# One attention and mixture-of-experts block on one core: transposes one tile further ahead, one reduction in place of three operations, u1 in front of the second norm's statistics

## The chip, the cores and the metric

The kernel runs on 1 core of one Trainium2 chip. The metric is the device time of one execution in microseconds (us), lower is better. The engines are TensorE (PE, matrix products), VectorE (DVE), ScalarE (ACT), GpSimd (POOL) and SyncE (SP, which issues DMAs here). Each engine works through its own program in order; the programs meet only at semaphores.

## The reference

`x` has 2 batches of 2048 tokens with 128 features. `mod` is made from a small conditioning vector.

```python
sa, ca, ga, sb, cb, gb = (mod[:, 0], mod[:, 1], mod[:, 2], mod[:, 3], mod[:, 4], mod[:, 5])
h = _layernorm(x, axis=-1) * (1 + ca) + sa
x = x + ga * _L0_attn_ref(h, ...)        # linear attention: elu(q)+1 features, 8 heads
h = _layernorm(x, axis=-1) * (1 + cb) + sb
x = x + gb * _L0_ffn_ref(h, ...)         # 8 experts, one expert for each token
# inside the attention part: msg from the heads, then
msg = msg @ Wm
x = x + _layernorm(msg, g1, b1)
mlp = relu(msg @ W1) @ W2
x = x + _layernorm(mlp, g2, b2)
# inside the expert part: probs = softmax(xt @ Wg); each expert selects its top T/E tokens,
# each token takes one expert e and its weight
out = out + gate[:, None] * (gelu(xt @ W1[e]) @ W2[e])
```

## The kernel before, in words

The 4096 tokens are 32 tiles of 128 rows, in 8 groups (g = 0 to 7) of 4 tiles. The program has three parts in time.

**Attention and the second norm** (up to about 126 us). A loop over steps s is written out by hand, the same on every engine, with each group some steps behind the one before. For group g:

- PE makes the attention output y1 in PSUM bank `pQ0` (L726) and the hidden layer m1 in `pH0`, `pH1` (L732), ACT sums the squares of y1 (L495, `sq1`), and DVE takes y1 out of `pQ0` as u1, scaled (`v_u1`, L1057). PE may overwrite `pQ0` with the next group's y1 only after that (L724). In the rows u1 is written to `scr`.
- PE makes y2 in `pQ1` (L741), ACT sums its squares (L495, `sq2`), DVE takes it out as u2 (L1062).
- POOL turns both sums of squares into 1/sqrt, `yr` (`yrs`, L271 and L272). It waits for sq1 and sq2.
- DVE adds both normalised terms to the residual (`v_x1`, L1074, eight operations, in two runs of four), and at once takes mean and variance of the new rows (`stats`, L929 and L932), still inside `v_x1`.
- POOL turns the variance into 1/sqrt, `rs` (`rs3`, L271 and L272). DVE makes `nm` from it (L1067), ACT writes the normalised rows (L512), PE transposes them (L750) and makes the router's logits (L757).

In step s, DVE runs `v_z(s)`, `nm` of group s-5, `v_x1(s-4)` with its statistics, `v_u1(s-2)`, `v_u2(s-3)`. POOL runs `qprime(s)` (L346), `rs3(s-4)`, `yrs(s-3)`, in that order. So POOL's `yrs` of a group stands behind `rs3` of the group before it.

**Routing** (126 to 174 us). DVE, ACT and PE search for each expert's threshold, rank the tokens and give each one a slot. PE sums a one-hot product into PSUM (`pG`, two parts for each slot), and DVE adds the two parts and converts the sum to the integer index `gidx` (L1247 to L1249). That sets `slots_done`.

**Experts** (174 us to the end). After `slots_done` POOL issues 28 gathers of 128 rows (L386), tile after tile, and behind them 28 scatters (L390), each of which waits for a count of finished additions (L397). Meanwhile 35 items go through PE, ACT and DVE: item i transposes a gathered tile (L871), ACT copies it out of PSUM (L588), PE multiplies by the expert's first matrix (L882), ACT applies gelu (L592), PE multiplies by the second (L891), DVE scales and adds (L1296, L1304). The last four tiles go through all experts beforehand ("dense" rows); their sums are chosen on DVE by eight operations between the first items (a copy and seven predicated copies, L1313 and L1316). SP loads each item's first matrix.

PE's order in an item is: first product of item i+1, transpose of tile i+2, second product of item i. ACT's is: gelu of item i+1, copy of tile i+2.

Of the kernel before, what the change touches and what calls it, by code (L numbers as in the profile page):

```python
# [8 lines left out]
ALU = mybir.AluOpType  # L9
ACT = mybir.ActivationFunctionType  # L10
AX = mybir.AxisListType

P = 128
B, L, D = 2, 2048, 128
# [4 lines left out]
NT = B * TB  # L19
GT = 4  # L20
G = NT // GT
# [10 lines left out]
NI = NT - GT + E - 1  # L32
# [4 lines left out]
NP = NT - GT  # L37
# [8 lines left out]
def build(nc, x, Wq, Wm, W1, W2, g1, b1, g2, b2, Wg, EW1, EW2, c, wmod, table, out):  # L46
    with ExitStack() as ctx:
        ctx.enter_context(nc.allow_low_precision(reason="sums kept in bf16 are whole numbers up to 256, which it holds exactly"))

        def sb(name, shape, dt=F32):  # L50
            return ctx.enter_context(nc.sbuf_tensor(name, shape, dt))

        def psum(name):
            return ctx.enter_context(nc.psum_tensor(name, [P, 512], F32))

        def sem(name):
            return ctx.enter_context(nc.semaphore(name))
# [60 lines left out]
        lo = sb("lo", [P, NT]); hi = sb("hi", [P, NT])  # L118
        lob = sb("lob", [P, NT], BF16); hib = sb("hib", [P, NT], BF16); count2 = sb("count2", [P, P, 2], BF16)
        val = sb("val", [P, 5, NT], BF16)  # L120
        inv = sb("inv", [P, 3, NI]); idf = sb("idf", [P, NT])
        gidx = sb("gidx", [P, NT], I32)
        flag = sb("flag", [P, NT]); wslot = sb("wslot", [P, NI])
        expf = sb("expf", [P, B, TB]); item = sb("item", [P, NT], BF16)
# [44 lines left out]
        pT, pF, pQ0, pQ1, pH0, pH1, pG, pL = (psum(n) for n in ("pT", "pF", "pQ0", "pQ1", "pH0", "pH1", "pG", "pL"))  # L169
# [13 lines left out]
        S = {n: sem(n) for n in names}  # L183
# [26 lines left out]
        def row4(r):  # L210
            return r.unsqueeze(1).to_broadcast([P, GT, D])
# [190 lines left out]
        def _(act):  # L402
# [183 lines left out]
            def a_xt(t):  # L586
                act.wait_ge(S["xt_ready"], t + 1)
                act.copy(xt[:, t, :], (pT, pF)[t % 2][:, 0:P]).then_inc(S["xt_done"], 1)  # L588

            def a_gelu(i):  # L590
                act.wait_ge(S["up_ready"], i + 1)
                act.activation(eh[:, i % 2, :], pH[i % 2][:, 0:F], ACT.Gelu).then_inc(S["eh_done"], 1)  # L592

            act.wait_ge(S["items_done"], 1)
            a_xt(0)
            a_gelu(0)
            a_xt(1)
            for i in range(NI - 1):
                a_gelu(i + 1)
                if i + 2 < NP:  # L600
                    a_xt(i + 2)


        @block.tensor
        def _(te):
# [263 lines left out]
            def p_xt(t):  # L869
                te.wait_ge(gathered[t], 16)  # L870
                te.transpose((pT, pF)[t % 2][:, 0:P], row[:, t, 0:D], ident[:, :]).then_inc(S["xt_ready"], 1)  # L871
# [3 lines left out]
            def p_up(i):  # L875
                if i % RQ == 0:
                    experts[:] = experts_of(mybir.EngineType.PE, i)
                e = experts[i % RQ]
                te.wait_ge(w_loaded[i % RW], 16 * (i // RW + 1))
                te.wait_ge(S["xt_done"], min(i + 1, NP))  # L880
                for f in range(2):
                    mm = te.matmul(pH[i % 2][:, f * P:(f + 1) * P], wcur[:, i % RW, f * P:(f + 1) * P],  # L882
                                   xt[:, bass.ds(i - e, 1), :], start=True, stop=True)
                mm.then_inc(S["up_ready"], 1)
                return e

            def p_down(i, e):
                te.wait_ge(S["eh_done"], i + 1)
                te.wait_ge(S["y_free"], i + 1)
                for f in range(2):  # L890
                    mm = te.matmul(pQ[i % 2][:, 0:D], eh[:, i % 2, f * P:(f + 1) * P], ew[:, bass.ds(e, 1), f * D:(f + 1) * D],  # L891
                                   start=(f == 0), stop=(f == 1))
                mm.then_inc(S["y_ready"], 1)
# [3 lines left out]
            def p_weights(h):  # L897
                te.wait_ge(S["ohw_ready"], h + 1)
                for t in range(h * NP // 2, (h + 1) * NP // 2):
                    mm = te.matmul(pL[:, 0:3 * NI], ohlo[:, t // 2, :, t % 2], ohw[:, t // 2, :, :, t % 2].rearrange("p v j -> p (v j)"),  # L900
                                   start=(t == 0), stop=(t == NP - 1))
                mm.then_inc(S["inv_ready"], 1)
# [2 lines left out]
            p_weights(0)  # L905
            e_now = p_up(0)
            p_xt(1)
            p_weights(1)
            for i in range(NI):
                e_next = p_up(i + 1) if i + 1 < NI else None  # L910
                if i + 2 < NP:
                    p_xt(i + 2)
                p_down(i, e_now)
                e_now = e_next

# [2 lines left out]
        def _(dve):  # L918
            n = 0

            def link(ins):
                nonlocal n
                n += 1
                ins.then_inc(S["dve"], 1)
                dve.wait_ge(S["dve"], n)

            def stats(g, ready):
                for t in range(GT):
                    last = dve.bn_stats(bn[:, g, t, :], x_sb[:, g * GT + t, :])  # L929
                link(last)  # L930
                for t in range(GT):
                    last = dve.bn_aggr(mv[:, g, t, :], bn[:, g, t, :])  # L932
                return last.then_inc(S[ready], 1)
# [78 lines left out]
            def v_ksum(b):  # L1012
                dve.wait_ge(S["feat_done"], GB * (b + 1))
                link(dve.reduce_sum(ksum[:, b:b + 1], ksp[:, b * GB:(b + 1) * GB], AX.X))
                dve.tensor_scalar(ksel[:, b, :], same16[:, 0:P:HD], ksum[:, b:b + 1], None, ALU.mult)
                dve.tensor_scalar(kdiag[:, b, :], ident[:, :], ksum[:, b:b + 1], None, ALU.mult).then_inc(S["ks_done"], 1)
# [31 lines left out]
            def v_z(g):  # L1048
                dve.wait_ge(S["den_ready"], g + 1)
                if g >= 2:  # L1050
                    dve.wait_ge(S["qp_done"], g - 1)
                link(dve.tensor_scalar(z[:, g % 2, :], pG[:, 0:GT * H], ATTN_EPS, None, ALU.add))
                dve.reciprocal(z[:, g % 2, :], z[:, g % 2, :]).then_inc(S["z_done"], 1)  # L1053

            def v_u1(g):
                dve.wait_ge(S["sq1"], g + 1)
                dve.tensor_tensor(u1[:, g % 3], pQ0[:, :].rearrange("p (t d) -> p t d", d=D), row4(rB[:, g // GB, :]),  # L1057
                                  ALU.mult).then_inc(S["u1_done"], 1)
# [6 lines left out]
            def v_xn3(g):  # L1065
                dve.wait_ge(S["rs3"], g + 1)
                dve.scalar_tensor_tensor(nm[:, g, :], mv[:, g, :, 0], -1.0, rs[:, g, :], ALU.mult, ALU.mult).then_inc(S["nm_done"], 1)  # L1067

            def v_x1(g):
                dve.wait_ge(S["yr_done"], g + 1)  # L1070
                for u, n in ((u1[:, g % 3], 0), (u2[:, g % 2], GT)):
                    for t in range(GT):
                        x1 = x_sb[:, g * GT + t, :]
                        last = dve.scalar_tensor_tensor(x1, u[:, t, :], yr[:, g % RY, n + t:n + t + 1], x1, ALU.mult, ALU.add)  # L1074
                    if n == 0:
                        link(last)
                last.then_inc(S["x1_done"], 1)
                if g == G - 1:
                    v_xn3(G - 2)
                dve.wait_ge(S["x1_done"], g + 1)  # L1080
                stats(g, "stats3")

            for s in range(G + 6):
                if s < G:
                    v_z(s)
                if s == 1:
                    v_ksum(1)
                    prep_scales()
                    v_acc(0)
                if s == 2:  # L1090
                    v_acc(1)
                if s == 3:
                    v_kvt(1)
                    v_acc(3)
                if s == 0:
                    v_acc(6)
                if 0 <= s - 5 < G and s - 5 != G - 2:
                    v_xn3(s - 5)
                if 0 <= s - 4 < G:
                    v_x1(s - 4)  # L1100
                if 0 <= s - 2 < G:
                    v_u1(s - 2)
                if 0 <= s - 3 < G:
                    v_u2(s - 3)
                if 2 <= s <= 3:
                    v_acc(2 * s - 2)
                if s == 4:
                    v_acc(G - 1)
# [135 lines left out]
            link(dve.scalar_tensor_tensor(wt[:, :], wt[:, :], 1.0 / TINY, mxf, ALU.mult, ALU.add))  # L1244
            dve.tensor_copy(val[:, 2, :], wt[:, :])
            dve.wait_ge(S["inv_ready"], 1)
            link(dve.tensor_copy(inv[:, 0:2, 0:NP], pG[:, 0:2 * NP].rearrange("p (v j) -> p v j", v=2)))  # L1247
            link(dve.tensor_tensor(idf[:, 0:NP], inv[:, 0, 0:NP], inv[:, 1, 0:NP], ALU.add))
            dve.tensor_copy(gidx[:, 0:NP], idf[:, 0:NP]).then_inc(S["slots_done"], 1)  # L1249

            dve.wait_ge(S["rbase_ready"], 2)
            link(dve.tensor_copy(endi[:, :], pH1[:, P:P + E]))
# [11 lines left out]
            for h in range(2):  # L1264
# [2 lines left out]
                for v in range(3):  # L1267
                    last = dve.tensor_tensor(ohw[:, bs, v, :, :], ohit[:, bs, :, :], pair(val[:, 2 + v, ts], NI), ALU.mult)
                last.then_inc(S["ohw_ready"], 1)
            link(dve.tensor_scalar(flag[:, 0:NP], idf[:, 0:NP], float(L), None, ALU.is_ge))  # L1270
            dve.wait_ge(S["items_done"], 1)

            def gate(t):
# [90 lines left out]
```

## Time and profile before

| what | value |
|---|---|
| median of 3 runs | 256.15 us (255.94 to 256.17) |
| the profiled execution, its own time | 255.86 us |
| its span, first to last instruction | 254.1 us |
| busy: PE, DVE, POOL, ACT | 186.3, 177.8, 131.6, 124.6 us |
| mean granted clock of TensorE | 0.88 of full speed |

The profiled execution took 255.86 us, of which 254.1 us lie between its first and its last instruction. The busy times are sums over stages with different limits, so none of them names the bound. The rows further down are read by stage. Times in rows are microseconds from the start of the span. In brackets stands how long the engine was idle before the row and what ended that; "issue" is time in which the profile shows nothing that was waited for.

### The profile page before, as it was taken

The numbers are of one execution on the slowest core, as the hardware profiler recorded it, in microseconds if no ns is written. First come the engines' busy times: TensorE is split into PE (matmuls) and PEld (weight loads), VectorE is DVE, ScalarE is ACT, GpSimd is POOL, SyncE is SP. The second block draws the span as 40 slices with busy tenths as digits, with TensorE's granted clock in tenths as the row PEclk, the third lists the DMA queues.
The fourth block names the chain that finished last, engine by engine and source line by source line (L and its number), as shares of the span: only waits on it lengthen the run. The fifth ranks groups of instructions, "written<-read, shape, count | busy, mean of one in ns | idle before, by whom it ended". The sixth has DMA issues, their size and how long they took to land.

```text
span 254.1 us, 4470 instructions
## 1 busy us (share of the span) xinstructions
PE 186.3 (73%) x1151; PEld 143.5 (56%) x1151; DVE 177.8 (70%) x659; ACT 124.6 (49%) x394; POOL 131.6 (52%) x205
## 2 busy tenths in 40 slices
PE   0688889979699778964868488989777749778500
PEld 0436658757667567664726162757666648668500
DVE  2769997999997777677188888999559843334400
ACT  2039994446469777764268677333333223333100
POOL 8746502125356643363039950004777877777771
PEclk9999999999979999895555757999999997999955
DMA  5893000000100000000005672001565566444210
GB/s 161 219 337 112 3 1 0 3 0 0 43 3 0 1 3 0 1 0 0 3 0 165 198 201 57 0 3 39 173 187 170 148 186 193 136 125 152 69 52 21
DMA packets 22009, 20.09 MB, mean 79 GB/s; under 512 B 2464, under 2 KB 19360, under 8 KB 21984
## 3 DMA queue, kind: packets, MB, share of 16 engines
q1 hardware_dynamic: 18752, 14.03, 18.9%
q0 software_dynamic: 2240, 5.51, 7.1%
q10 hardware_dynamic: 992, 0.27, 0.8%
q8 instruction: 10, 0.16, 0.2%
q14 instruction: 15, 0.12, 0.2%
HBM read 13.51 MB, written 6.29 MB: 78 GB/s over the span
## 4 chain that ended last, share of the span: by engine, by line
DVE 36%; PE 31%; POOL 11%; issue 9%; ACT 8%; DMA 2%; POOLq 1%; DVEq 0%; SPq 0%
PE pH L882 9%; DVE x_sb L1074 7%; DVE scr L1155 6%; PE pQ L795 4%; DVE bn L929 3%; ACT u L592 3%; POOL yr L272 3%; POOL out_dram L390 3%; DVE t L1026 3%; PE pQ L891 2%; PE pQ L625 2%; PE pL L757 2%; POOL rs L272 2%; DVE x_sb L1027 2%; DMA hid<-in_L_ffn_W_dram 2%
## 5 line engine op out<-in xcount | busy, mean ns | idle before, releaser
L386 POOL DMA_INDIRECT rows<-table_dram,gidx x28 | 30.3, 1083 | 32.5 <-DVE gidx L1249 24.3
L882 PE MATMUL pH<-x_sb,hid 128*128 (+1 forms) x140 | 25.0, 302 | 12.0 <-ACT x_sb L588 7.8
L390 POOL DMA_INDIRECT out_dram<-rows,gidx x28 | 27.8, 994 | 8.5 <-issue 7.0
L592 ACT ACTIVATE u<-pH 128x256 f32<-128x256 f32 x35 | 13.4, 383 | 38.4 <-PE pH L882 38.4
L1296 DVE SCALAR_TENSOR_TENSOR t<-pQ,wslot,scr 128x128 f32<-128x128 f32 x35 | 12.3, 351 | 24.6 <-PE pQ L891 24.3
L882 PEld LDWEIGHTS pH<-x_sb,hid 128*128 128x128 f32 x140 | 18.8, 195 | 17.4 <-issue 17.2
L891 PE MATMUL pQ<-ew,u 128*128 (+1 forms) x140 | 22.4, 284 | 0.3 <-DVE t L1296 0.3
L346 POOL TENSOR_TENSOR scr<-feat,z 128x512 f32<-128x512 f32 x8 | 9.6, 1201 | 23.0 <-DVE z L1053 23.0
L271 POOL TENSOR_SCALAR ve<-mv 128x4 f32<-128x4 f32 x16 | 3.4, 214 | 32.3 <-DVE mv L932 32.1
L891 PEld LDWEIGHTS pQ<-ew,u 128*128 128x128 f32 x140 | 19.1, 198 | 0.6 <-ACT u L592 0.5
L495 ACT ACTIVATE sqj<-pQ 128x128 bf16<-128x128 f32 x64 | 16.6, 273 | 5.3 <-PE pQ L741 2.6
L512 ACT ACTIVATE rows<-x_sb,nm,rs 128x128 f32<-128x128 f32 x32 | 13.2, 482 | 12.1 <-DVE nm L1067 12.0
L741 PEld LDWEIGHTS pQ<-w,hid 128*128 128x128 f32 x128 | 15.7, 194 | 5.2 <-issue 5.2
L1074 DVE SCALAR_TENSOR_TENSOR x_sb<-scr,yr,x_sb 128x128 f32<-128x128 f32 x32 | 12.2, 441 | 8.8 <-POOL yr L272 8.8
L732 PE MATMUL pH<-qT,mall 128*128 128x512 f32 x32 | 18.1, 696 | 0.0
L929 DVE BATCH_NORM_STATS2 bn<-x_sb 128x6 f32<-128x128 f32 x64 | 13.9, 279 | 5.1 <-DMA x_sb<-in_L_attn_x_dram 4.9
L272 POOL TENSOR_TENSOR rs<-ve,neghalf 128x4 f32<-128x4 f32 x16 | 16.2, 1014 | 1.3
L741 PE MATMUL pQ<-w,hid 128*128 128x128 f32 x128 | 15.7, 276 | 0.8 <-DVE u L1062 0.8
L365 POOL TENSOR_TENSOR t<-rows,cbR 128x512 f32<-128x512 f32 x7 | 8.9, 1265 | 12.6 <-DVE khi L1145 11.8
L726 PE MATMUL pQ<-mall,qT 128*128 128x128 f32 x64 | 9.3, 290 | 7.7 <-DVE scr L1057 7.7
L272 POOL TENSOR_TENSOR yr<-yv,neghalf 128x8 f32<-128x8 f32 x8 | 13.5, 1693 | 0.7
L726 PEld LDWEIGHTS pQ<-mall,qT 128*128 128x128 f32 x64 | 8.0, 197 | 9.2 <-issue 4.7
(299 smaller groups left out, 508.9 us busy)
## 6 DMA issues: line engine op xcount, KB each, us to landing
hid<-in_L_ffn_W_dram SPq DMA_DIRECT2D x35, 128.0 KB, 2.2
table_dram<-x_sb SPq DMA_DIRECT2D x9, 256.0 KB, 2.8
x_sb<-in_L_attn_x_dram SPq DMA_DIRECT2D x8, 256.0 KB, 5.9
table_dram<-rows SPq DMA_DIRECT2D x7, 256.0 KB, 2.3
ew<-in_L_ffn_W_dram SPq DMA_DIRECT2D x2, 512.0 KB, 7.9
w1d<-in_L_ffn_W_dram SPq DMA_DIRECT2D x1, 1024.0 KB, 10.7
rows<-table_dram,gidx POOLq DMA_INDIRECT x28, 3.1
out_dram<-rows,gidx POOLq DMA_INDIRECT x28
```

Of the source, the lines that this page charges most:

```text
L272: return gp.tensor_tensor(dst, tmp, neghalf[:, 0:width], ALU.pow)
L386: gp.indirect_dma_start(row[:, t, :], None, table[:, :], bass.IndirectOffsetOnAxis(gidx[:, t:t + 1], 0), bounds_check=B * L - 1, oob_is_er ...
L390: gp.indirect_dma_start(out.rearrange("b l d -> (b l) d"), bass.IndirectOffsetOnAxis(gidx[:, t:t + 1], 0), row[:, t, D:2 * D], None, bound ...
L495: last = act.activation(sqj[:, g % 2, k * GT + t, :], pQ[k][:, t * D:(t + 1) * D], ACT.Square, accum_out=ssq[:, g % RY, k * GT + t:k * GT ...
L592: act.activation(eh[:, i % 2, :], pH[i % 2][:, 0:F], ACT.Gelu).then_inc(S["eh_done"], 1)
L726: mm = te.matmul(pQ0[:, t * D:(t + 1) * D], qT[:, g % 2, t * P:(t + 1) * P], mall[:, b, 0:D], start=True, stop=True)
L732: mm = te.matmul(pH[f][:, :], mall[:, b, D + f * P:D + (f + 1) * P], qT[:, g % 2, :], start=True, stop=True)
L741: mm = te.matmul(pQ1[:, t * D:(t + 1) * D], hid[:, g % 2, f, t * P:(t + 1) * P], w2[:, f, :], start=(f == 0), stop=(f == 1))
L882: mm = te.matmul(pH[i % 2][:, f * P:(f + 1) * P], wcur[:, i % RW, f * P:(f + 1) * P], xt[:, bass.ds(i - e, 1), :], start=True, stop=True)
L891: mm = te.matmul(pQ[i % 2][:, 0:D], eh[:, i % 2, f * P:(f + 1) * P], ew[:, bass.ds(e, 1), f * D:(f + 1) * D], start=(f == 0), stop=(f == 1))
L929: last = dve.bn_stats(bn[:, g, t, :], x_sb[:, g * GT + t, :])
L1074: last = dve.scalar_tensor_tensor(x1, u[:, t, :], yr[:, g % RY, n + t:n + t + 1], x1, ALU.mult, ALU.add)
```

## The change

1. PE transposes gathered tile i+3 where it transposed tile i+2, and ACT copies tile i+3 behind the gelu of item i+1. One more transpose and copy stand ahead of the loop.
2. The copy of two PSUM parts to SBUF, their addition and the conversion to integers become one `tensor_reduce` that reads PSUM and writes `gidx`. The tile `idf` goes; `flag` is made from `gidx`.
3. The statistics of the second norm leave `v_x1` and become `v_stats3`, called behind `v_u1`.

```diff
             a_xt(0)
+            a_xt(1)
             a_gelu(0)
-            a_xt(1)
+            a_xt(2)
             for i in range(NI - 1):
                 a_gelu(i + 1)
-                if i + 2 < NP:
-                    a_xt(i + 2)
+                if i + 3 < NP:
+                    a_xt(i + 3)
...
             p_xt(1)
+            p_xt(2)
             p_weights(1)
             for i in range(NI):
                 e_next = p_up(i + 1) if i + 1 < NI else None
-                if i + 2 < NP:
-                    p_xt(i + 2)
+                if i + 3 < NP:
+                    p_xt(i + 3)
                 p_down(i, e_now)
...
                 if g == G - 1:
                     v_xn3(G - 2)
+
+            def v_stats3(g):
                 dve.wait_ge(S["x1_done"], g + 1)
                 stats(g, "stats3")
...
                 if 0 <= s - 2 < G:
                     v_u1(s - 2)
+                if 0 <= s - 4 < G:
+                    v_stats3(s - 4)
                 if 0 <= s - 3 < G:
                     v_u2(s - 3)
...
-            link(dve.tensor_copy(inv[:, 0:2, 0:NP], pG[:, 0:2 * NP].rearrange("p (v j) -> p v j", v=2)))
-            link(dve.tensor_tensor(idf[:, 0:NP], inv[:, 0, 0:NP], inv[:, 1, 0:NP], ALU.add))
-            dve.tensor_copy(gidx[:, 0:NP], idf[:, 0:NP]).then_inc(S["slots_done"], 1)
+            dve.tensor_reduce(gidx[:, 0:NP], pG[:, 0:2 * NP].rearrange("p (v j) -> p j v", v=2), AX.X, ALU.add).then_inc(S["slots_done"], 1)
...
-            link(dve.tensor_scalar(flag[:, 0:NP], idf[:, 0:NP], float(L), None, ALU.is_ge))
+            dve.wait_ge(S["slots_done"], 1)
+            link(dve.tensor_scalar(flag[:, 0:NP], gidx[:, 0:NP], float(L), None, ALU.is_ge))
```

DVE's program in one step of the second norm (s = 6), before. `x_sb<-scr` and `x_sb<-u2` are the two halves of `v_x1`, `scr<-pQ0` is u1, `u2<-pQ1` is u2:

```order
L1067 SCALAR_TENSOR_TENSOR nm<-mv,rs 128x4
L1074 SCALAR_TENSOR_TENSOR x_sb<-scr,yr,x_sb 128x128 x4
L1074 SCALAR_TENSOR_TENSOR x_sb<-u2,yr,x_sb 128x128 x4
L929 BN_STATS bn<-x_sb 128x6 x4
L932 BN_AGGR mv<-bn 128x2 x4
L1057 TENSOR_TENSOR scr<-pQ0,rB 128x512
L1062 TENSOR_TENSOR u2<-pQ1,rC 128x512
L1052 TENSOR_SCALAR z<-pG 128x32
```

The same step of the change:

```order
L1069 SCALAR_TENSOR_TENSOR nm<-mv,rs 128x4
L1076 SCALAR_TENSOR_TENSOR x_sb<-scr,yr,x_sb 128x128 x4
L1076 SCALAR_TENSOR_TENSOR x_sb<-u2,yr,x_sb 128x128 x4
L1059 TENSOR_TENSOR scr<-pQ0,rB 128x512
L931 BN_STATS bn<-x_sb 128x6 x4
L934 BN_AGGR mv<-bn 128x2 x4
L1064 TENSOR_TENSOR u2<-pQ1,rC 128x512
L1054 TENSOR_SCALAR z<-pG 128x32
```

u1 moved from behind the two rows of statistics to in front of them. This holds in six steps, s = 4 to 9, with u1 of groups 2 to 7 in front of the statistics of groups 0 to 5; in steps 10 and 11 there is no u1.

PE's program at the start of the item loop, before. L871 is a transpose, L900 the sums for the slots' weights, L882 and L891 the two products of an item:

```order
L882 MATMUL pH0<-x_sb,hid 128x128 x2
L871 MATMUL pF<-ident,rows2 128x128
L900 MATMUL pL<-featT 128x105 x14
L882 ISA
L882 MATMUL pH1<-x_sb,hid 128x128 x2
L871 MATMUL pT<-ident,rows2 128x128
L891 MATMUL pQ0<-ew,u2 128x128 x2
L882 ISA
L882 MATMUL pH0<-x_sb,hid 128x128 x2
```

The same place of the change:

```order
L883 MATMUL pH0<-x_sb,hid 128x128 x2
L872 MATMUL pF<-ident,rows2 128x128
L872 MATMUL pT<-ident,rows2 128x128
L901 MATMUL pL<-featT 128x105 x14
L883 ISA
L883 MATMUL pH1<-x_sb,hid 128x128 x2
L872 MATMUL pF<-ident,rows2 128x128
L892 MATMUL pQ0<-ew,u2 128x128 x2
L883 ISA
L883 MATMUL pH0<-x_sb,hid 128x128 x2
```

One more transpose (tile 2, into `pT`) stands ahead of the loop, and every later one is of the tile one further on.

## Rows read from the trace of the kernel before

**Rows 1.** Page: costliest groups (busy, mean ns; idle before, releaser); then L386's durations, min/median/max.

```profile
L386 POOL DMA_INDIRECT rows<-table_dram,gidx x28 | 30.3, 1083 | 32.5 <-DVE gidx L1249 24.3
L390 POOL DMA_INDIRECT out_dram<-rows,gidx x28 | 27.8, 994 | 8.5 <-issue 7.0
...
L386 POOL DMA_INDIRECT rows<-table_dram,gidx x28: 994/998/1503, 174.3 to 211.9; - x28
```

**Rows 2.** Timeline, 80 to 88 us, DVE (start us, duration us).

```profile
80.16 1.92 DVE L1074 SCALAR_TENSOR_TENSOR x_sb<-scr,yr,x_sb 128x128 f32<-128x128 f32 x4 [1.74 <-POOL yr L272]
82.11 1.14 DVE L1074 SCALAR_TENSOR_TENSOR x_sb<-u,yr,x_sb 128x128 f32<-128x128 f32 x4
83.29 0.87 DVE L929 BATCH_NORM_STATS2 bn<-x_sb 128x6 f32<-128x128 f32 x4
...
84.49 0.66 DVE L1057 TENSOR_TENSOR scr<-pQ,rB 128x512 f32<-128x512 f32 x1
85.06 0.68 DVE L1062 TENSOR_TENSOR u<-pQ,rC 128x512 f32<-128x512 f32 x1
...
87.99 1.92 DVE L1074 SCALAR_TENSOR_TENSOR x_sb<-scr,yr,x_sb 128x128 f32<-128x128 f32 x4 [1.74 <-POOL yr L272]
```

**Rows 3.** Timeline, the same stretch, POOL.

```profile
84.66 0.20 POOL L271 TENSOR_SCALAR ve<-mv 128x4 f32<-128x4 f32 x1 [3.52 <-DVE mv L932]
84.94 1.01 POOL L272 TENSOR_TENSOR rs<-ve,neghalf 128x4 f32<-128x4 f32 x1
86.03 0.20 POOL L271 TENSOR_SCALAR yv<-ssq 128x8 f32<-128x8 f32 x1
86.31 1.64 POOL L272 TENSOR_TENSOR yr<-yv,neghalf 128x8 f32<-128x8 f32 x1
```

**Rows 4.** Timeline, the same stretch, ACT: last squares of y1 and of y2.

```profile
80.92 0.20 ACT L495 ACTIVATION_READ_ACCUMULATOR sqj<-pQ 128x1 f32 x1
...
83.06 0.22 ACT L495 ACTIVATION_READ_ACCUMULATOR sqj<-pQ 128x1 f32 x1
```

**Rows 5.** Waits, whole span: engine, line and what it waited for: us, times, longest.

```profile
PE pQ L726 <- DVE scr L1057: 7.7, 6, 2.2
...
POOL yv L271 <- ACT sqj L495: 1.8, 1, 1.8
```

**Rows 6.** Timeline, 106 to 111 us: the last step with u1 in it.

```profile
107.95 0.20 POOL L271 TENSOR_SCALAR yv<-ssq 128x8 f32<-128x8 f32 x1
...
109.91 1.14 DVE L1074 SCALAR_TENSOR_TENSOR x_sb<-scr,yr,x_sb 128x128 f32<-128x128 f32 x4 [1.45 <-POOL yr L272]
```

**Rows 7.** Timeline, 172 to 176 us: the slots' indices, the first gather, a small reduction.

```profile
172.77 0.21 DVE L1247 COPY inv<-pG 128x56 f32<-128x56 f32 x1
...
173.24 0.18 DVE L1249 CAST gidx<-idf 128x28 int32<-128x28 f32 x1
...
174.34 1.50 POOL L386 DMA_INDIRECT rows<-table_dram,gidx  x1 [24.29 <-DVE gidx L1249]
...
174.79 0.43 DVE L1261 TENSOR_REDUCE eidf<-feat 128x35 f32<-128x280 f32 x1
```

**Rows 8.** Timeline, 188 to 249 us: the item loop, gathers and scatters.

```profile
189.08 0.71 PE L882 MATMUL pH<-x_sb,hid 128*128 x4 [0.37 <-ACT x_sb L588]
...
190.57 0.35 DVE L1296 SCALAR_TENSOR_TENSOR t<-pQ,wslot,scr 128x128 f32<-128x128 f32 x1 [0.17 <-PE pQ L891]
190.71 0.71 PE L882 MATMUL pH<-x_sb,hid 128*128 x4 [0.37 <-ACT x_sb L588]
...
196.21 0.73 DVE L1316 COPY_PREDICATED u<-wd,yd 128x512 f32<-128x512 int32 x1
...
196.44 1.34 POOL L386 DMA_INDIRECT rows<-table_dram,gidx  x1 [0.30 <-issue]
...
239.49 0.68 DVE L1304 TENSOR_TENSOR rows<-rows,t 128x128 f32 x2
...
248.28 0.98 POOL L390 DMA_INDIRECT out_dram<-rows,gidx  x1 [0.30 <-issue]
```

More of the change, by code:

```diff
@@ L120, in build @@
         val = sb("val", [P, 5, NT], BF16)
-        inv = sb("inv", [P, 3, NI]); idf = sb("idf", [P, NT])
+        inv = sb("inv", [P, 3, NI])
         gidx = sb("gidx", [P, NT], I32)
```

## The prediction

> **What bounds the kernel now.** The chain of waits names DVE and PE for a third each, which helps little, so I read it by stage and asked in each what runs without a gap.
>
> From 64 to 110 us it is a ring of DVE and POOL. In one turn, DVE waits 1.74 us for POOL's `yr`, runs `v_x1` from 80.16 us, then the statistics from 83.29, then u1 from 84.49 and u2 from 85.06 [rows 2]. POOL sat idle 3.52 us until DVE's variance was there, made `rs` until 85.95, began `yv` at 86.03 and finished `yr` at 87.95 [rows 3]. DVE starts the next `v_x1` at 87.99, 7.83 us after the last [rows 2]. So the ring is: x1, statistics, rs3 of that group, yrs of the next group, x1. The link that is easy to miss is the third: yrs needs only the sums of squares, and those lay ready, for y1 at 81.12 and for y2 at 83.28 [rows 4], but on POOL it stands behind rs3, which waits for the statistics. Whatever DVE does between x1 and the statistics lengthens the turn; what it does behind them (u1, u2, z, nm) lies beside POOL's 3.3 us and costs nothing.
>
> From 174 us the bound is POOL alone. Its 28 gathers and 28 scatters follow each other with 0.30 us between, the gathers at a median of 1.00 us, the scatters at a mean of 0.99; the 8.5 us idle before the scatters are these gaps, 28 times 0.30 [rows 1, 8]. They begin one operation after `gidx` [rows 7] and end with the span. The item loop is not that bound: its last additions are done at 240.2 us, and the last scatter, which waits for all of them, starts at 248.28 [rows 8], 8.1 us later.
>
> **The change, part by part.**
>
> *u1 in front of the statistics.* Nothing is added. The statistics start later by one step of u1: from u1's start to u2's start it is 85.06 - 84.49 = 0.57 us [rows 2]. Against that, statistics start 0.04 us after x1's end now (82.11 + 1.14 = 83.25 [rows 2]), a gap for their own wait that u1 would cover. So the turn grows by 0.53 to 0.57 us; I take 0.55. It happens in six turns (u1 of groups 2 to 7, steps 4 to 9), and each delays POOL's rs3, then the yrs queued behind it, then the next x1, so the delays add up: 6 x 0.55 = 3.3 us. u1 itself waits for nothing in front: its squares are in at 81.12, x1 ends at 83.25. In the first of the six turns DVE has other work as well and POOL's operations may overlap differently; that could take up to 0.3 off, and a full 0.57 each would be 3.4, so 3.0 to 3.4.
>
> What does it give back? u1 frees `pQ0` one block of statistics earlier, 84.49 - 83.25 = 1.24 us, for PE's y1 of the next group, and PE does wait for u1: 7.7 us in six waits [rows 5]. But PE's products feed the squares, and these are 2.7 us ahead of the yrs that reads them (83.28 against 86.03 [rows 3, 4]). Of POOL's yrs only one is put down to a wait for ACT's squares, 1.8 us [rows 5], at the first group, ahead of any changed turn. At the last changed step `yv` starts at 107.95 and x1 follows at 109.91, behind `yr` [rows 6]. So this 1.24 us goes into slack. Behind the ring nothing is shorter: steps 10 and 11 keep their order, and the logits follow the last x1.
>
> [...]
>
> *The reduction.* Copy, addition and conversion take from 172.77 to 173.24 + 0.18 = 173.42, 0.65 us [rows 7]. One reduction takes their place. The trace has none of 56 elements to 28; the reduction of 280 elements takes 0.43 and the copy of the same 56 from PSUM 0.21 [rows 7], so it lies between these, saving 0.22 to 0.44. It has the copy's element count, so I take 0.25 us, and save 0.4. The first gather waits for this and nothing else, and POOL runs without a gap from there, so all of it counts. The new wait ahead of `flag` is for something long done: nothing.
>
> *Transposes one tile further ahead.* In the loop, PE's first product waits 0.37 us for ACT's copy of its tile, and that copy stands behind a gelu; the turn is 190.71 - 189.08 = 1.63 us [rows 8]. With the tile copied one item sooner this wait goes, and next come DVE, which has only 0.17 us free in an item with a predicated copy [rows 8] (1.46 us), and then the gathers (1.30). The items finish earlier, but behind them stands POOL with 8.1 us to spare: directly the edit is worth nothing.
>
> It acts on POOL in another way. A gather that starts while DVE runs a predicated copy is held: copy from 196.21, gather from 196.44, 1.34 us instead of 1.00 [rows 1, 8]. Its next start is then 1.64 us later, just the item loop's turn, so the following gather meets the next copy at the same point. That lock is dear: the gathers' mean times 28 is 30.3 us, against 28 x 0.998 = 27.9, so 2.4 us of stretching; 0.5 of it is the first gather (1.50, [rows 7]), about 1.8 lies beside these copies. With a shorter item turn a locked gather loses only the difference: 1.46 - 1.30 = 0.16 us in each of seven copies, 1.1 in all, or nothing if the starts fall between the copies. So what now costs 1.8 may cost 0 to 1.1, and if phases are bad, seven full holds of 0.34 and a little more, 2.6. Bounds: a gain of 1.8 to a loss of 0.8. I take a gain of 0.9, about the middle between the two shorter outcomes (1.8 - 1.1 = 0.7 and 1.8), nearer the lock, which traps gathers by itself.
>
> **Sum.** 255.86 (the profiled execution) + 3.3 - 0.4 - 0.9 = 257.9. The median of the runs is 0.29 above that execution, so 258.1 us against 256.15: slower by 2.0, 0.8%.
>
> **The rivals.**
>
> 1. *u1 is free and the ring does not grow.* This needs yrs to be held by something other than rs3: if in most turns POOL began `yv` more than 0.1 us after rs ends, because squares came late, DVE's order would not matter and an earlier u1 would even bring the squares forward. Then only the other parts remain: 256.15 - 0.4 - 0.9 = 254.8 us, faster. Were the 1.24 us of the earlier u1 to come on top, it would be 253.6. It decides as soon as the squares come more than 2.7 us later than now. Against it: `yv` starts 0.08 us behind rs [rows 3], and in the last of these turns, too, x1 at 109.91 waited for POOL [rows 6]. I give it 9%.
> 2. *The gathers stay locked.* DVE's turn may stay above 1.6 us, or the copies meet other gathers. Then 256.15 + 3.3 - 0.4 = 259.0 us. For it: the lock finds its phase by itself. 23%.
> 3. *Gathers are held more.* With items closer together, additions and gates on DVE also fall on gather starts. If 12 more gathers lost the 0.34 us that a predicated copy costs one, that is 4.1 on top of rival 2: 263 us. Against it, most gathers are at the 1.00 us of an undisturbed one although such operations run all the time [rows 1]. 4%.
>
> The forecast has the remaining 64%. Its own range: 3.0 to 3.4, less 0.2 to 0.45, and from 1.8 off to 0.8 on: 256.9 to 260.0. The ends need three bad or good terms at once, so with rivals 1 and 3 left out, and the smallest sums let in, 256.5 to 259.8 should hold 8 in 10. A measurement here tells a difference of about 0.2%, 0.5 us, from none. Faster than that: rival 1, 9%. Within it: the low edge of the forecast, if the lock goes and the ring grows by less than 0.4 a turn, 7%. Slower: 84%.
>
> **What the profile of the changed kernel should show.** In the stretch from 80 us: u1 between x1 and the statistics, POOL's wait for the variance at about 4.1 us instead of 3.52, a turn of 8.4 instead of 7.83 us, `yv` still right behind rs, and the last x1 3.3 us later. PE's wait for u1 may stay as long, since PE waits once a turn and the turn grows. One reduction of about 0.25 us ahead of the first gather. Items of about 1.3 to 1.5 us, done well before the last scatter; gathers and scatters still without gaps; L386's sum below 30.3 us. The prediction is wrong if the turn does not grow, if `yv` waits for squares, or if a scatter waits for an addition for more than the 0.30 us gap.

## The result, and the profile after

The changed kernel takes 257.92 us in the median of 17 runs (257.61 to 258.52), the kernel before 256.17 in 17 runs beside them. The ratio is 1.0066, with a 95% interval of 1.0051 to 1.0082: slower by 1.7 us (1.3 to 2.1). Here and below, medians are over all executions, while ratios and their intervals leave out those more than 1.5% above the fastest of the same kernel. The prediction was 258.1 us, 0.8% slower. The profiled execution took 258.01 us, 2.15 more than the profiled one of before, and its span is 256.3 us, 2.2 more. So the two traces can be set beside each other.

The loop of the second norm first. Timeline of the kernel after, 80 to 89 us, DVE (answers to [rows 2]):

```profile
80.50 1.92 DVE L1076 SCALAR_TENSOR_TENSOR x_sb<-scr,yr,x_sb 128x128 f32<-128x128 f32 x4 [1.84 <-POOL yr L272]
82.45 1.14 DVE L1076 SCALAR_TENSOR_TENSOR x_sb<-u,yr,x_sb 128x128 f32<-128x128 f32 x4
83.51 0.68 DVE L1059 TENSOR_TENSOR scr<-pQ,rB 128x512 f32<-128x512 f32 x1
84.11 0.86 DVE L931 BATCH_NORM_STATS2 bn<-x_sb 128x6 f32<-128x128 f32 x4
...
86.80 0.16 DVE L1069 SCALAR_TENSOR_TENSOR nm<-mv,rs 128x4 f32<-128x4 f32 x1 [0.35 <-POOL rs L272]
88.80 1.40 DVE L1076 SCALAR_TENSOR_TENSOR x_sb<-scr,yr,x_sb 128x128 f32<-128x128 f32 x2 [1.84 <-POOL yr L272]
```

The same stretch, POOL (answers to [rows 3]):

```profile
85.47 0.20 POOL L271 TENSOR_SCALAR ve<-mv 128x4 f32<-128x4 f32 x1 [3.99 <-DVE mv L934]
85.75 1.01 POOL L272 TENSOR_TENSOR rs<-ve,neghalf 128x4 f32<-128x4 f32 x1
86.85 0.20 POOL L271 TENSOR_SCALAR yv<-ssq 128x8 f32<-128x8 f32 x1
```

u1 (L1059) stands between x1 and the statistics. x1's second run ends at 82.45 + 1.14 = 83.59, and the statistics start at 84.11, 0.52 us later, where it was 0.04, so 0.48 us more. The turn grew by as much, from 7.83 to 88.80 - 80.50 = 8.30. POOL waits 3.99 us for the variance instead of 3.52, and `yv` still starts 0.09 us behind the end of `rs` (85.75 + 1.01). Nothing in the ring was replaced, it is the old ring with one more operation in it.

PE's wait for u1 fell only from 7.7 us in six to 6.4 in five (waits, whole span, answer to [rows 5]):

```profile
PE pQ L727 <- DVE scr L1059: 6.4, 5, 1.7
```

Where the slots become indices, 175 to 177 us (answer to [rows 7]), one reduction takes 0.21 us, as the copy alone did:

```profile
175.84 0.21 DVE L1253 TENSOR_REDUCE gidx<-pG 128x28 int32<-128x56 f32 x1
...
176.96 1.51 POOL L386 DMA_INDIRECT rows<-table_dram,gidx  x1 [24.53 <-DVE gidx L1253]
```

The first gather starts 1.12 us after that reduction's start; before, it was 174.34 - 172.77 = 1.57 us from the copy's start. That is 0.45 us saved.

The gathers and scatters of the page (answers to [rows 1]):

```profile
L386 POOL DMA_INDIRECT rows<-table_dram,gidx x28 | 30.0, 1070 | 32.8 <-DVE gidx L1253 24.5
L390 POOL DMA_INDIRECT out_dram<-rows,gidx x28 | 27.7, 990 | 8.5 <-issue 7.3
```

In sum the gathers became only 0.3 us shorter. Timeline of after, DVE's copies and the fold behind them, 191 to 203 us:

```profile
191.89 0.74 DVE L1321 COPY_PREDICATED u<-wd,feat 128x512 f32<-128x512 int32 x1
192.51 0.34 DVE L1301 SCALAR_TENSOR_TENSOR t<-pQ,wslot,scr 128x128 f32<-128x128 f32 x1
...
199.91 0.74 DVE L1321 COPY_PREDICATED u<-wd,yd 128x512 f32<-128x512 int32 x1
...
201.25 1.15 DVE L1325 SCALAR_TENSOR_TENSOR u<-u,wt,gbR 128x128 f32<-128x128 f32 x4
202.29 0.36 DVE L1301 SCALAR_TENSOR_TENSOR t<-pQ,wslot,scr 128x128 f32<-128x128 f32 x1
```

And POOL's gathers, 191 to 204 us:

```profile
191.96 1.50 POOL L386 DMA_INDIRECT rows<-table_dram,gidx  x1 [0.30 <-issue]
193.76 1.04 POOL L386 DMA_INDIRECT rows<-table_dram,gidx  x1 [0.30 <-issue]
195.10 1.03 POOL L386 DMA_INDIRECT rows<-table_dram,gidx  x1 [0.30 <-issue]
...
200.45 1.04 POOL L386 DMA_INDIRECT rows<-table_dram,gidx  x1 [0.30 <-issue]
201.79 1.47 POOL L386 DMA_INDIRECT rows<-table_dram,gidx  x1 [0.31 <-issue]
```

The items now follow each other every 1.34 us, and six gathers in a row are locked to the copies (each meets a copy at the same point) at 1.03 to 1.04 us, where before five took 1.25 to 1.34. But one gather pays 0.50 us on the way into the lock (191.96, beside the copy at 191.89) and one 0.47 on the way out (201.79, beside the fold).

One stretch moved that the change doesn't touch. Before, DVE waited 0.42 us for PE's product with the threshold; after, 1.10. Timeline of before, 156 to 159 us:

```profile
156.74 1.10 PE L785 MATMUL pQ<-h2T,w1d 128*128 128x512 f32 x2
...
157.78 0.39 PE L826 MATMUL pG<-ident,thi 128*128 128x8 f32 x2
...
158.21 0.42 DVE L1192 TENSOR_TENSOR eq<-pr,pG 128x256 bf16<-128x256 f32 x1 [0.42 <-PE pG L826]
```

Timeline of after, 159 to 162 us:

```profile
159.12 1.89 PE L786 MATMUL pQ<-h2T,w1d 128*128 128x512 f32 x2
...
160.86 0.37 PE L827 MATMUL pG<-ident,thi 128*128 128x8 f32 x2
...
161.27 0.42 DVE L1198 TENSOR_TENSOR eq<-pr,pG 128x256 bf16<-128x256 f32 x1 [1.10 <-PE pG L827]
```

In windows of 1 us the granted clock (the number behind PE's busy time and instruction count; then share and rate of DMA) was 1.00 around the first product, before:

```profile
157.00:158.00 1.00, 1.00 (x5) 1.00 0.00 0
```

and still 0.50 around it in after, the lower of the two levels, with PE 91% busy:

```profile
159.00:160.00 1.00, 0.91 (x2) 0.50 0.00 0
160.00:161.00 1.00, 1.00 (x5) 0.65 0.00 0
```

So the same product of a dense row took 1.89 us instead of 1.10 and the threshold's product (L826, in after L827), which stands behind it on PE, came 1.74 us after its start instead of 1.04.

**The sum**, from the starts of the same operations in both traces (after less before): the first x1 starts 0.75 us earlier (63.17 against 63.92, ahead of the changed part); six turns +2.99 (48.98 against 45.99; the first grew by 0.61); the seventh +0.12; from there to DVE's last operation ahead of the slots (`item`, 172.13 and 175.20) +0.71, of which 0.68 is that wait; slots to the first gather -0.45; gathers -0.37; scatters -0.11. Together +2.14 at the last scatter.

### The profile page after: what moved, and what is told of

Same layout as the page of the kernel before. It is cut to its first block, busy times and chain, and to the rows that moved or that the text cites. A ratio compares the mean times of both kernels' runs of the same rounds, so it can differ in the third digit from the quotient of the medians.

```text
span 256.3 us, 4468 instructions
## 1 busy us (share of the span) xinstructions
PE 184.8 (72%) x1151; PEld 144.3 (56%) x1151; DVE 176.1 (69%) x657; ACT 124.2 (48%) x394; POOL 131.1 (51%) x205
## 4 chain that ended last, share of the span: by engine, by line
DVE 40%; PE 25%; POOL 15%; issue 9%; ACT 4%; DMA 3%; SPq 1%; DVEq 1%; POOLq 1%
DVE x_sb L1076 7%; DVE scr L1161 6%; POOL out_dram L390 5%; POOL yr L272 4%; PE pH L883 4%; PE pQ L796 4%; PE pQ L892 3%; DVE bn L931 3%; DMA hid<-in_L_ffn_W_dram 3%; DVE t L1028 3%; POOL rs L272 2%; PE pL L758 2%; DVE scr L1059 2%; PE pQ L626 2%; DVE x_sb L1029 2%
## 5 line engine op out<-in xcount | busy, mean ns | idle before, releaser
L386 POOL DMA_INDIRECT rows<-table_dram,gidx x28 | 30.0, 1070 | 32.8 <-DVE gidx L1253 24.5
L883 PE MATMUL pH<-x_sb,hid 128*128 (+1 forms) x140 | 23.3, 290 | 5.0 <-DMA hid<-in_L_ffn_W_dram 4.0
L892 PE MATMUL pQ<-ew,u 128*128 (+1 forms) x140 | 23.1, 289 | 1.4 <-ACT u L592 0.7
L742 PEld LDWEIGHTS pQ<-w,hid 128*128 128x128 f32 x128 | 17.6, 215 | 7.5 <-issue 7.5
L742 PE MATMUL pQ<-w,hid 128*128 128x128 f32 x128 | 17.7, 298 | 3.4 <-DVE u L1064 3.4
L733 PE MATMUL pH<-qT,mall 128*128 128x512 f32 x32 | 16.8, 651 | 0.0
L495 ACT ACTIVATION_READ_ACCUMULATOR sqj<-pQ 128x1 f32 x64 | 13.6, 212 | 0.0
```

The lines of the kernel that those rows point to most:

```text
L386: gp.indirect_dma_start(row[:, t, :], None, table[:, :], bass.IndirectOffsetOnAxis(gidx[:, t:t + 1], 0), bounds_check=B * L - 1, oob_is_er ...
L495: last = act.activation(sqj[:, g % 2, k * GT + t, :], pQ[k][:, t * D:(t + 1) * D], ACT.Square, accum_out=ssq[:, g % RY, k * GT + t:k * GT ...
L733: mm = te.matmul(pH[f][:, :], mall[:, b, D + f * P:D + (f + 1) * P], qT[:, g % 2, :], start=True, stop=True)
L742: mm = te.matmul(pQ1[:, t * D:(t + 1) * D], hid[:, g % 2, f, t * P:(t + 1) * P], w2[:, f, :], start=(f == 0), stop=(f == 1))
```

## The experiments

A table first. Each ratio is against runs of the kernel before beside it (their medians are 256.16 to 256.66 us). The last three columns are worked out from the timelines of all twelve profiles: the stretch from the first to the last start of x1 (seven turns), DVE's wait for the threshold, and the stretch from `item` to the first scatter, in which the slots' indices and all gathers lie.

| kernel | median us | ratio [95%] | x1 to x1 | wait | item to scatter |
|---|---|---|---|---|---|
| before | 256.17 | | 50.11 | 0.42 | 41.08 |
| after | 257.92 | 1.0066 [1.0051, 1.0082] | 53.22 | 1.10 | 40.26 |
| e1 | 259.16 | 1.0101 [1.0078, 1.0124] | 53.09 | 1.25 | 41.77 |
| e2 | 255.36 | 0.9949 [0.9928, 0.9970] | 50.11 | 0.41 | 40.27 |
| e3 | 255.27 | 0.9965 [0.9942, 0.9989] | 50.16 | 1.18 | 40.30 |
| e4 | 262.10 | 1.0201 [1.0145, 1.0257] | 56.39 | 0.42 | 40.99 |
| e5 | 261.23 | 1.0174 [1.0132, 1.0217] | 54.61 | 1.48 | 40.39 |
| e6 | 261.70 | 1.0203 [1.0160, 1.0247] | 54.85 | 0.98 | 40.44 |
| e7 | 255.07 | 0.9930 [0.9902, 0.9957] | 50.11 | 0.95 | 39.29 |
| e8 | 258.18 | 1.0069 [1.0041, 1.0096] | 50.12 | 0.42 | 40.28 |
| e9 | 250.58 | 0.9762 [0.9730, 0.9794] | 44.80 | 0.42 | 40.30 |
| e10 | 250.12 | 0.9743 [0.9707, 0.9779] | 43.64 | 0.42 | 40.38 |

**e1: u1 alone** is moved in the kernel before (part 3 of the diff).

> The kernel before with u1 in front of the statistics, nothing else. Theory (the ring of DVE and POOL): each of six turns grows by the 0.48 us that the profile after shows (8.31 against 7.83, 7.52 against 7.04), so 2.9 us slower, about 259.1. Rival 1 (u1 is free, the extra time of the change comes from elsewhere, such as TensorE's lower clock ahead of the slots): within 0.7 us of before, turns of 7.83 us.

Measured: turns of 9.01, three of 8.30, 7.53 and 7.51 us, together 2.96 more than before (after has 2.99). The time grew by 1.0%. The theory held: this edit alone costs 2.96 us of ring. (This profile's gathers, one of them held to 1.79 us, and its threshold wait come on top.)

**e2: the transposes alone** (part 1 of the diff).

> The kernel before with the transposes three tiles ahead, nothing else. Theory (POOL's chain of gathers and scatters is the bound, the items are not): only the gathers' stretching changes, from 2.4 us in all towards the 2.0 us that the profile after shows, so 0.3 to 0.9 us faster, 255.3 to 255.9, although the items' turn falls from 1.63 to about 1.34 us. Rival (the item loop holds the end): about 0.3 us for each of 28 items, over 5 us faster. Rival 2 of the prediction (gathers stay locked): no change.

Measured: 0.3 to 0.7% faster, the gathers 0.79 us shorter in sum (29.54 against 30.33), the items at 1.34 us. The gain that the theory gave to the gathers is there; the 5 us of the rival, in which the item loop holds the end, are not.

**e3: transposes and reduction**, without the move of u1.

> Transposes and reduction without the move of u1. Theory: the run with the transposes alone less 0.45 us (the reduction of 0.21 us starts the first gather 1.12 us after its own start, where copy, addition and conversion took 1.57), so 0.8 to 1.4 us faster than before, 254.8 to 255.4. Rival (the first gather waits for something else than the index): no faster than the run with the transposes alone.

Measured: the first gather follows `item` 0.46 us sooner than in before (1.75 us against 2.21), as in after, yet the median is that of e2. The table's last column says why: 40.30 against 40.27. The first gather came earlier while the items' copies did not move with it, so another gather met a copy and was held (1.48 us at 189.54). All seven kernels with both parts (after, e3, e5, e6, e8, e9, e10) show such a gather of 1.48 to 1.50 us on the way into the lock; e2 has none there. In these traces the reduction's gain was given back inside the gathers; the medians of e2 and e3 alone could not tell 0.45 us from nothing.

**e7: the kernel before without its predicated copies**, to see what they cost the gathers.

```diff
-                    dve.copy_predicated(accd, wd[:, :, k:k + 1].bitcast(I32).to_broadcast([P, GT, D]), yde[k]).then_inc(S["acc_d"], 1)
+                    dve.memset(dig[:, 2:3], 0.0).then_inc(S["acc_d"], 1)
```

> The kernel before, in which the seven predicated copies of the dense rows are left out (a small write stands for each), so the last four tiles get the first expert's rows alone. Theory (a gather that starts beside a predicated copy is held, and the item loop's turn locks the two together): gathers 13 to 18 take 1.00 us, L386's sum falls from 30.3 us to about 28.7, 1.6 us faster, about 254.5. Rival (the gathers are stretched by transfers or by the item loop's other work): the sum stays above 30 us.

Measured: every gather at 0.99 to 1.00 us but the first (1.52) and the third (1.11), in sum 28.58, so 1.75 us less than before, and the kernel 0.4 to 1.0% faster. The hold by these copies is shown. Without them the gathers are 1.75 us shorter, and 1.57 of that is the excess over 1.00 us of the five gathers that had started beside a copy (0.25, 0.32, 0.34, 0.32, 0.34).

e7 also differs from before only behind the threshold, and e2 from e3 too. Their waits for the threshold are 0.95 against 0.42, and 0.41 against 1.18 us. So this wait varies between executions of the same instructions, and the 0.68 us in after's trace can't be booked to the change.

**e8: three dense products moved back**, in e3, away from the threshold's product.

```diff
-                   (d_up, 5), (d_up, 6), (d_up, 7))
+                   (d_up, 5), (d_up, 6))
...
-            d_up(8)
...
+            d_up(7)
+            d_up(8)
             d_down(2)
             d_up(9)
             d_down(3)
-            d_up(10)
...
+            d_up(10)
             d_up(11)
```

> Transposes and reduction, and four of PE's dense products (up 7, 8 and 10) further back, so that none stands between the last count and the threshold's product on PE. Theory (DVE's wait for the threshold, 0.42 us in some runs and 1.1 to 1.25 in others, is PE working off such a product at the lower clock in front of it): the wait falls to about 0.4 us or less, 0.7 us faster than transposes and reduction alone, about 254.5. Rival (the wait is that product's own latency, or PE falls behind further on): no faster.

Measured: the wait is 0.42 us, which by the paragraph above a single profile can't put down to the edit, and the time grew to 258.18 us (e3: 255.27), as the rival had it: PE fell behind later. Timeline of e8, DVE, 164 to 168 us; e3 had 0.32 us here:

```profile
167.63 0.42 DVE L1219 TENSOR_TENSOR place<-rank,pT 128x256 f32<-128x256 bf16 x1 [2.53 <-PE pH L849]
```

The next four go to the ring itself. By the prediction, `yrs` behind `rs3` on POOL is the link that makes the statistics count. If so, taking that link out should open the ring and make u1's place free.

**e4: yrs ahead of rs3**, in the kernel before.

```diff
-                if 0 <= s - 4 < G:
-                    rs3(s - 4)
                 if 0 <= s - 3 < G - 1:
                     yrs(s - 3)
+                if 0 <= s - 4 < G:
+                    rs3(s - 4)
```

> The kernel before, but POOL makes yr of group s-3 ahead of rs3 of group s-4, where it was behind it. Theory (the statistics are in the ring only because yrs stands behind rs3 on POOL): the ring opens, and the turns fall from 7.83 us to what the next engine needs, about 6.4 us (PE is busy 6.35 us of a turn), so 4 to 8 us faster in all. Rival 1 (x1 waits for squares or for PE): turns stay near 7.8 us, within 1 us of before.

Measured: 2% slower, turns of 8.15 to 9.20 us. The expected gain fell. Waits of e4, 62 to 112 us:

```profile
ACT rows L512 <- DVE nm L1067: 16.5, 5, 4.8
POOL yv L271 <- ACT sqj L495: 10.3, 3, 4.9
DVE nm L1067 <- POOL rs L272: 9.9, 4, 2.7
```

On DVE x1 stands behind `nm` of the group before it, which needs `rs`, and `rs` now stands behind `yr`; `yr` waits for the squares, and on ACT these stand behind the normalised rows that need `nm`. The order on two more engines ties the groups together in the same way as POOL's did.

**e5: the same order on all three**: after without its part 3, `yrs` ahead of `rs3`, DVE's `nm` behind x1, ACT's normalised rows behind the squares. The edit on POOL is that of e4; the other two:

```diff
-                if 0 <= s - 5 < G and s - 5 != G - 2:
-                    v_xn3(s - 5)
                 if 0 <= s - 4 < G:
                     v_x1(s - 4)
+                if 0 <= s - 5 < G and s - 5 != G - 2:
+                    v_xn3(s - 5)
...
-                if 0 <= s - 5 < G:
-                    a_xn3(s - 5)
...
                     a_square(s - 3, 1, "y2_ready", "sq2")
+                if 0 <= s - 5 < G:
+                    a_xn3(s - 5)
```

> Transposes and reduction without the move of u1, and in the loop of the second norm three things in another order: POOL makes yr of group s-3 ahead of rs3 of group s-4, DVE makes nm of group s-5 behind v_x1(s-4) and not ahead of it, ACT normalises group s-5 behind the squares of its step. Theory (the run with yrs alone in front showed why it was slower: x1 stood on DVE behind nm, which waits for rs3; with all three moved no operation of x1's way waits for the statistics): turns of 6.2 to 6.9 us instead of 7.83, held by PE (busy 6.35 us of a turn) and DVE, so 4 to 7 us faster than transposes and reduction alone (255.3), 248 to 251. Rival (x1 waits for squares anyway): turns of 7.5 us and more, less than 2 us faster.

Measured: 1.7% slower. One turn fell to 6.58 us, others rose to 9.5. Waits of e5, 62 to 112 us:

```profile
POOL yv L271 <- ACT sqj L495: 8.6, 3, 3.5
...
PE pT L751 <- ACT rows L512: 6.5, 4, 2.0
```

PE's transposes (L751) of a normalised group stand ahead of y1 and y2 of later ones, so PE was the fourth engine with the old order.

**e6: e5 with u1 in front of the statistics.**

> The run before this one with u1 in front of the statistics as well. Theory (u1's place costs only because the statistics are in the ring): within 1 us of that run, either way, and up to 1 us faster if PE's wait for u1 is now on the way. Rival (u1 in front costs its 0.48 us a turn in any order): 2.9 us slower than it.

Measured: 0.5 us above e5, with overlapping intervals. In this order of the engines u1's place is not worth 2.9 us.

**e9: e5 with the fourth engine turned too.** PE's transposes go behind y2, ACT's copy of them behind the squares.

```diff
-                if 0 <= s - 6 < G:
-                    p_tx3(s - 6)
                 if 0 <= s - 2 < G:
                     p_y1(s - 2)
                 if 0 <= s - 3 < G:
                     p_y2(s - 3)
+                if 0 <= s - 6 < G:
+                    p_tx3(s - 6)
...
-                if 0 <= s - 6 < G:
-                    a_h2(s - 6)
...
+                if 0 <= s - 6 < G:
+                    a_h2(s - 6)
                 if 0 <= s - 5 < G:
                     a_xn3(s - 5)
```

> e5 with two more operations moved to the end of their engine's step: PE's transposes of the third norm (tx3 of group s-6) behind its second product y2, and ACT's copy of them (h2) behind the second squares, ahead of xn3. In e5, PE waited 1.5 to 1.6 us for xn3 ahead of these transposes, with y1 of a later group queued behind them, and x1 waited for POOL's factors, which waited 3.4 us for the squares. Theory (the order of PE and ACT, not an engine's work, set e5's turns): with the third norm behind the feedforward products on every engine, PE's wait for xn3 no longer delays the squares, the turns fall from 7.8 to 9.5 us to about 6.5 to 7 us, as the second turn of e5 (6.58), and the six turns take 40 to 43 us instead of 46.0 in before: 250 to 253 us. Rival (work of PE at its lower clock sets the turns that were 9.46): the turns stay above 8 us and the time at 258 to 262.

Measured: 250.58 us, 2.1 to 2.7% faster than before; turns of 8.14, then 6.54 to 6.65 and 5.76, six in 40.23 us. The theory held, the rival on PE's clock fell. Timeline of e9, DVE, 82 to 85 us:

```profile
82.22 0.38 DVE L934 BATCH_NORM_AGGREGATE mv<-bn 128x2 f32<-128x6 f32 x4
82.52 0.13 DVE L1069 SCALAR_TENSOR_TENSOR nm<-mv,rs 128x4 f32<-128x4 f32 x1
...
84.65 1.14 DVE L1076 SCALAR_TENSOR_TENSOR x_sb<-scr,yr,x_sb 128x128 f32<-128x128 f32 x4 [0.32 <-POOL yr L272]
```

The same stretch, POOL:

```profile
82.70 0.20 POOL L271 TENSOR_SCALAR yv<-ssq 128x8 f32<-128x8 f32 x1 [2.09 <-ACT sqj L495]
82.98 1.64 POOL L272 TENSOR_TENSOR yr<-yv,neghalf 128x8 f32<-128x8 f32 x1
84.70 0.36 POOL L271 TENSOR_SCALAR ve<-mv 128x4 f32<-128x4 f32 x1
```

`yv` now waits 2.09 us for squares and not for the statistics; `ve` and `rs` come behind `yr`, and `nm` on DVE waits for nothing. DVE is left 0.32 us idle in this turn of 6.56 us. PE waits for u1 ahead of y1 in it. Timeline of e9, PE, 78 to 86 us:

```profile
83.39 1.13 PE L727 MATMUL pQ<-mall,qT 128*128 128x128 f32 x8 [0.31 <-DVE scr L1059]
```

**e10: e9 with u1 in front of the statistics.**

> e9 with u1 in front of the statistics, so that it differs from e9 by this alone. Theory: where the statistics are not a link of the ring, the place of u1 costs nothing and may bring PE's y1 forward: from 1 us faster to 0.5 us slower than e9. Rival (u1's place costs 0.48 us in each of six turns, as in the kernel before): 2.9 us slower than e9.

Measured: 250.12 us, 2.2 to 2.9% faster than before, 0.5 below e9 with overlapping intervals; its turns are 5.7 to 6.1 us behind the first. The edit that cost 2.96 us in the ring of before costs nothing here. `yv` still waits for squares. Timeline of e10, POOL, 78 to 86 us:

```profile
82.29 0.20 POOL L271 TENSOR_SCALAR yv<-ssq 128x8 f32<-128x8 f32 x1 [2.52 <-ACT sqj L495]
```

In these two profiles the edit even shortens the six turns, from 40.23 to 37.77 us. That y1 comes there without the wait for u1 that e9 has in the turn shown fits this, but it isn't shown to be the cause. The seventh turn gives 1.30 us of that back (5.87 us instead of 4.57, with PE's granted clock at 0.75 in it instead of 1.00). The medians show no more than the 0.5 us. Both e9 and e10 beat the kernel before and the changed one.

## Why the prediction was right, and where a step missed

*The ring, and u1 in it.* Right in mechanism: e1 shows the loss by this edit alone, after's rows show `yv` right behind `rs`, and e9 and e10 show that it is the order across the groups that makes u1 count. The term was mis-sized: 0.55 us for each turn, taken from u1's start to u2's start, was 0.48 in each but the first. In after u1's step is 0.60 us (83.51 to 84.11), but it starts 0.08 us ahead of x1's end, as consecutive DVE rows overlap, and it replaces the gap of 0.04: 0.48 is left. The first turn grew by 0.61, where I had allowed for less than the others. In sum +2.99, just below the 3.0 to 3.4 of my bounds. The forecast that u1's earlier release of `pQ0` goes into slack holds: an earlier y1 can pay only where the squares are what `yrs` waits for, as in e10. By the Trainium skill (Perfetto Trace Analysis, Optimization Strategies), when PE is idle one should optimise the engines that block the critical path. The runs agree with that condition: PE's wait for u1 is not in the ring of before, and e1, which shortens the way to u1, is 1.0% slower; in e10, where the squares end the wait, the same edit costs nothing.

*The reduction.* The step itself was right, 0.45 us for the 0.4 that I took, with 0.21 us for the operation, the lower bound. That "all of it counts" failed: I let the first gather's gain run through to the end, but the gathers' phase against DVE's copies moved with it, and one more hold of about 0.45 us took it back (e2 against e3).

*The transposes.* That they act only through the gathers was right (e2, e7), and so was the rule for a lock's price, the items' turn less 1.30 us. Its size was wrong: I took 1.46 us for the turn that DVE allows, so 0.16 for each gather, and it measured 1.34 and 0.03 to 0.04. I had put the copy down with its whole row of 0.73, but the next DVE row starts 0.62 us after the copy's start (191.89 to 192.51). The term of 0.9 measured 0.8 in e2 and 0.37 in after; the difference is the entry hold just named. I had counted the holds inside the lock and not those at its two ends, 0.50 and 0.47 us.

*What cancelled, and luck.* Reduction and transposes were to give 1.3 us and gave 0.82 in the traces (41.08 to 40.26). The ring cost 3.11 in seven turns for 3.3. So the change's own terms sum to 2.2 us by the traces (with 0.11 from the scatters), 1.7 by the medians, for a predicted 2.0. The wait for the threshold, not in the prediction, gave 0.68 us of the profiled difference, and the earlier first x1 took 0.75 off; neither belongs to the change as far as these runs show (the first x1 starts between 63.17 and 64.89 us in the twelve profiles). That these two offset each other, and that the ring's smaller loss offset the smaller gain of the gathers, is luck: the forecast came nearer than its terms. What decides the clock at that place stays open. The upper end of the widest range adds up to 260.15 us, not 260.0, which changes nothing here.

*Rivals.* That u1 is free needs squares that come late; e9 and e10 are that case, and there it is free. That the gathers stay locked was true in a form that cost little, because the lock's price fell with the items' turn. That more gathers are held was true of the two at the lock's ends.

## What to carry to other kernels

When an engine's operation waits for a late step of one group and stands in front of an early step of the next group, it couples the groups, and every engine that keeps that order is a link of its own. Turning the order on one engine (e4) or on three of four (e5) made the kernel 2.0 and 1.7% slower; on all four (e9) it made it 2.4% faster, of which about 0.35% is the transposes and the reduction (e3). Before moving an operation earlier for the engine that waits for it, look whether the operation it displaces is in the ring. And an operation that starts a train of transfers sooner can lose its gain if the train then meets other work at a worse moment.

## What was not expected of the hardware

A gather that starts beside a predicated copy is held until about 0.57 us after the copy's start, whatever its own start, if the point is reckoned as its start plus its excess over the 1.00 us of a free gather: 196.44 + 0.34 is 196.78, the copy began at 196.21 [rows 8]; 191.96 + 0.50 is 192.46, that copy began at 191.89. The second of these points lies 0.05 us ahead of the next DVE row (192.51), and that row starts 0.12 us before the copy's own row ends. The gather held beside the fold comes to 201.79 + 0.47 = 202.26, again just ahead of the next DVE row (202.29). So these holds end about where the copy or the fold makes way on DVE.

By the Trainium skill (SBUF — State Buffer, Who interferes with whom) a DVE instruction with two inputs in SBUF contends with a GpSimd instruction that reads SBUF, and the shared ports are an exclusive lock. The holds by the copies fit that. But two inputs alone make no hold here: in before, ten products in a row with two SBUF inputs (L1274, 178.57 to 181.28) leave the gathers at 178.86 and 180.16 at 0.99 and 1.00 us, and in e7 a gather at 200.83 takes 1.00 beside the same fold (200.81). No run here separates the port from other causes.

At the threshold the same instructions (e8 alone has others there) met TensorE's clock at the full level in some executions and at the lower one in others: the wait is 0.41 or 0.42 us in six of the twelve profiles, and in all of these the granted clock is 1.00 in the two microseconds ahead; in the other six it is 0.95 to 1.48, and the clock is 0.50 at the start of that stretch. One profile for each kernel is too little to book such a wait to an edit.
